# The last norm's statistics and roots taken batch by batch inside the second attention

## The chip, the core and the metric

The kernel runs on one core of a Trainium2 chip. The metric is the time of one execution on the device, in microseconds. Three runs of the kernel before took 1903.3, 1903.0 and 1905.22 us; their median is 1903.3 us.

## What is computed

The reference is a decoder of two layers over 16 batches of 256 tokens with 128 features (x), and a context of 1601 rows for each batch. The first layer has a masked cross-attention with 16 heads and a mixture of 16 experts (four for each token). The second has a cross-attention with normalised queries and keys and two heads, then a shared expert and one of 32 routed experts for each token. Ahead of each part x goes through a layer norm without gain. The stretch that matters here:

```python
x = x + _L1_xattn_ref(ctx_1024, _layernorm(x, axis=-1), mask_BxS2_bk0, ...)
x = x + _L1_ffn_ref(_layernorm(x, axis=-1), ...)

def _layernorm(x, axis=-1, eps=1e-05):
    m = jnp.mean(x, axis=axis, keepdims=True)
    v = jnp.var(x, axis=axis, keepdims=True)
    return (x - m) / jnp.sqrt(v + eps)

# the start of _L1_ffn_ref
shared_out = _swiglu(x, shared_gate_w, shared_up_w, shared_down_w)
logits = x @ gate_w
topk_ids = jnp.argmax(logits, axis=-1)
topk_val = jnp.max(logits, axis=-1)
scores = jax.nn.sigmoid(topk_val)[:, None]
xs = x * scores
```

The second `_layernorm` is the norm that is changed. It works on x as the second attention leaves it.

## The kernel before

x stays in SBUF as 32 tiles (`x_sb`, NT = 32), each of 128 tokens (on the partitions) by 128 features. A batch has two tiles (QT = 2). The program is a row of functions, each with one block of code for each of the five engines. Within a function the engines run by themselves and wait for each other by semaphores; between two functions there is a barrier of all engines, so a function starts when the slowest engine of the one ahead is done. The order of an engine's instructions is the order in which the Python code issues them.

`l1_attention` (line 2027) is the second attention over the last window of 512 context rows and a batch's own 256 latent rows. It is written as a software pipeline over the 16 batches: in turn i, TensorE makes batch i's scores (`scores_of`, four pairs of head and tile), turns batch i-1's probabilities (`turn`), multiplies them with the values (`values`), and turns and projects batch i-2's heads. VectorE takes each score tile out of PSUM with its maximum (`reduce_one`, line 2202), moves every second group of turned probabilities (`move`, line 2220), divides the heads (`give_heads`, i-2), and adds the projection and the bias to x (`add_to_x`, i-3, lines 2247 and 2249). Then come the new maximum (`raise_max`), the next batch's mask and the rescaling. ScalarE takes the exponentials (`weigh`, line 2169) and moves the other groups (line 2153). GpSimd has no work in this function.

`layer_norm` (line 130) is the norm. It is called as "ln3" for the last norm, with `gate` as the weights of the projection behind it, and works in four parts of eight tiles. For each part, VectorE takes eight statistics (`bn_stats`, line 165) and merges them into mean and variance (`bn_aggr`, line 168), and adds epsilon (line 170). GpSimd raises this to the power -0.5 (line 189). VectorE makes the shift (line 173) and scales one tile of each four (line 177), ScalarE the three others (line 198). TensorE turns four tiles at a time (line 217), ScalarE moves them to SBUF (line 203), and TensorE multiplies each with the gate's weights into the logits (line 224). VectorE takes the next part's statistics ahead of the shift and the scaling of the part before. SyncE issues the loads of the routed experts' weights (line 158) in the same function.

Behind it are `l1_route` (the choice of an expert and the place of each token), `l1_shared` (the shared expert, and the rows sent to a sorted buffer in memory), a wait for the weights, and `l1_routed`.

## Time and profile before

| | us |
|---|---|
| median of three runs | 1903.3 |
| the profiled execution, its own time | 1906.04 |
| the profiled execution, span from first to last instruction | 1904.4 |
| TensorE busy | 1621.2 |
| VectorE busy | 1024.6 |
| ScalarE busy | 866.9 |
| GpSimd busy | 321.2 |

The profiled execution's own time is 1.6 us above its span, which leaves out what lies ahead of the first instruction and behind the last one. PE is TensorE, PEld its weight loads, DVE VectorE, ACT ScalarE, POOL GpSimd, SP SyncE. In a timeline a row holds the start, the time to the end of its last instruction, the engine and line, what is written and read, how many instructions are merged, and in brackets for how long the engine was idle and who released it. Instructions of one engine overlap a little in their records, so eight of them can take less than eight times one.

### The profile page before, as it was taken

The page shows a single profiled execution, that of the slowest core. Times are in us where ns is not written, and L with a number is a line of the kernel's source. Part 1 is how long each engine was busy: PE and PEld are TensorE (multiplying, and loading weights), DVE is VectorE, ACT ScalarE, POOL GpSimd, SP SyncE. Part 2 cuts the span into 40 slices and gives each one's busy share as a digit, 9 for nine tenths or more (in the row PEclk, how much of TensorE's full clock was granted, in tenths as well). Part 3 has the DMA queues.
Part 4 walks back from the last instruction along what each step waited for, and adds up shares of the span by engine and source line. Part 5 has one row for each costly group of instructions (what it writes and reads, how often), then busy time and mean ns, then how long its engine had stood idle before and what let it go on. Part 6 is the DMA issues. An engine that isn't in the chain of part 4 may idle for free. (4 is left out here: it accounts for less than half of the span.)

```text
span 1904.4 us, 35796 instructions
## 1 busy us (share of the span) xinstructions
PE 1621.2 (85%) x10907; PEld 1059.6 (56%) x11005; DVE 1024.6 (54%) x3347; ACT 866.9 (46%) x1301; POOL 321.2 (17%) x556
## 2 busy tenths in 40 slices
PE   3369999998999999669999999999764999977597
PEld 2134444444444444356777777777563888864364
DVE  6547667666766766533444434444454565644343
ACT  4236555565555556523444444444252444443132
POOL 2211111111111111102010000000141000011545
PEclk9689999999999999758999999999887999967799
DMA  2434333344433332311101111111001111152322
GB/s 86 95 65 61 49 48 57 58 59 59 58 48 49 57 57 31 90 17 46 51 33 50 37 47 50 39 45 39 13 1 33 51 39 45 37 210 73 108 79 71
DMA packets 91959, 106.62 MB, mean 56 GB/s; under 512 B 11912, under 2 KB 74554, under 8 KB 90742
## 3 DMA queue, kind: packets, MB, share of 16 engines
q1 hardware_dynamic: 80886, 86.35, 21.8%
q10 hardware_dynamic: 7808, 11.54, 1.7%
q0 software_dynamic: 3072, 6.44, 1.0%
q8 instruction: 87, 1.43, 0.4%
q14 instruction: 106, 0.87, 0.2%
HBM read 71.39 MB, written 33.95 MB: 55 GB/s over the span
## 5 line engine op out<-in xcount | busy, mean ns | idle before, releaser
L938 DVE CUSTOM_DVE_ANT_0 masked<-ps_s,mask_bf 128x512 bf16<-128x512 f32 x512 | 344.6, 690 | 151.9 <-PE ps_s L617 69.4
L1451 DVE SCALAR_TENSOR_TENSOR x_sb<-e_ps_y,weight,x_sb 128x128 f32 x512 | 144.3, 344 | 281.6 <-PE e_ps_y L1269 281.6
L1269 PEld LDWEIGHTS e_ps_y<-w,e_hid 128*128 128x128 f32 x2048 | 248.2, 192 | 57.4 <-issue 34.4
L1269 PE MATMUL e_ps_y<-w,e_hid 128*128 128x128 f32 x2048 | 249.3, 275 | 0.0
L1369 ACT ACTIVATE e_hid<-e_ps_h,b 128x512 f32<-128x512 f32 x256 | 173.8, 687 | 165.0 <-PE e_ps_h L1256 159.7
L617 PE MATMUL ps_s<-k_st,q_st 128*128 128x512 bf16 x416 | 160.0, 385 | 70.9 <-DVE m_win L938 42.1
L1256 PE MATMUL e_ps_h<-xlnT,w 128*128 x448 | 210.8, 593 | 0.0
L641 PE MATMUL ps_p<-q_st,k_st 128*128 128x256 bf16 x1048 | 201.1, 274 | 0.0
L830 ACT ACTIVATE probsT<-ps_p 128x1024 f32<-128x1024 f32 x130 | 133.0, 1023 | 89.1 <-PE ps_p L641 88.3
L830 ACT ACTIVATE xln<-ps_p 128x1024 f32<-128x1024 f32 x132 | 135.1, 1024 | 81.9 <-PE ps_p L641 81.1
L641 PEld LDWEIGHTS ps_p<-q_st,k_st 128*128 128x128 bf16 x1048 | 103.0, 98 | 85.3 <-issue 1.3
L617 PEld LDWEIGHTS ps_s<-k_st,q_st 128*128 128x128 bf16 x512 | 49.9, 97 | 154.1 <-DVE m_win L938 93.4
L637 PE MATMUL ps_p<-maskT,ident_bf 128*128 128x512 bf16 x320 | 121.6, 380 | 3.5 <-issue 2.7
L1256 PEld LDWEIGHTS e_ps_h<-xlnT,w 128*128 128x128 f32 x448 | 76.5, 191 | 53.5 <-issue 53.5
L2202 DVE CUSTOM_DVE_ANT_0 b_scores<-b_ps_s,b_neg 128x768 f32<-128x768 f32 x64 | 61.1, 955 | 76.4 <-PE b_ps_s L2083 76.4
L824 ACT ACTIVATE q_st<-ps_p 3x1024 bf16<-3x1024 f32 x65 | 65.9, 1014 | 78.2 <-PE ps_p L628 78.1
L650 PE MATMUL ps_o<-probsT,v 128*9 128x256 f32 x1056 | 81.7, 381 | 5.7 <-ACT oT L806 1.0
L650 PE MATMUL ps_o<-xln,v 128*9 128x256 f32 x1056 | 81.6, 381 | 4.7
L2082 PE MATMUL b_ps_s<-b_kT,qbd 128*128 128x512 f32 x128 | 67.3, 608 | 17.4 <-DMA b_kT<-kT_scratch 17.4
L552 POOL TENSOR_TENSOR a_passed<-a_zeros 128x1 f32<-128x1 f32 x64 | 12.3, 193 | 397.5 <-DVE neg_m L960 284.7
L637 PE MATMUL ps_p<-mask_kept,ident_bf 128*128 128x512 bf16 x204 | 78.7, 386 | 0.0
L2111 PE MATMUL b_ps_o<-b_v,xln 128*128 128x64 f32 x512 | 66.7, 273 | 0.0
(331 smaller groups left out, 2564.8 us busy)
## 6 DMA issues: line engine op xcount, KB each, us to landing
k_st<-k_parts SPq DMA_DIRECT2D x128, 128.0 KB
sorted_x<-e_empty SPq DMA_DIRECT2D x16, 528.0 KB
xln<-sorted_x SPq DMA_DIRECT2D x24, 264.0 KB, 2.9
k_parts<-key_parts SPq DMA_DIRECT2D x16, 384.0 KB
q_st<-q_parts SPq DMA_DIRECT2D x32, 192.0 KB
ctx_sb<-in_ctx SPq DMA_DIRECT2D x17, 256.0 KB, 15.0
e_rows<-in_ctx SPq DMA_DIRECT2D x16, 256.0 KB, 3.1
v_scratch<-e_v_out ACTq DMA_DIRECT2D x16, 256.0 KB, 2.0
```

The source lines that it names most:

```text
L617: pe.matmul(ps_s[j % 2][:], q_st[:, half, h, t * P:(t + 1) * P], k_st[:, half, h, :], start=True, stop=True).then_inc(sem["s_ps"], 1)
L637: pe.matmul(bank, ident_bf[:], mask[:, k, :].unsqueeze(1).broadcast_to([P, 2, S]), start=True, stop=False)
L641: mm = pe.matmul(bank[:, c, :], k_st[:, half, h, k * P:(k + 1) * P], q_st[:, half, h, :], start=False, stop=(c == 1))
L650: mm = pe.matmul(ps_o[32 * i:32 * i + DV, quad % 2, :], v[:, half, k, h, :], probsT[quad % 2][:, k, i, :], start=(k == 0), stop=(k == KT - 1),
L830: act.activation(probsT[quad % 2][:, k].rearrange("p (a h) q -> p a (h q)", a=2), ps_p[step % 2][:], ACT.Exp, scale=SCALE0).then_inc(sem[" ...
L938: dve.tensor_tensor_reduce(masked[:, j % 2, :], ps_s[j % 2][:], mask_bf[:, j // 4, wi, :], 1.0, NO_MAX, ALU.add, ALU.max, m_win[:, c:c + 1 ...
L1256: mm = pe.matmul(ps_h[e % 2][:, half, :], w1[:, e, half * P:(half + 1) * P], xlnT[:, bass.ds(c * CH, CH)], start=True, stop=True)
L1269: mm = pe.matmul(ps_y[e % 2][:, t, :], hid[:, e % 2, half, t * P:(t + 1) * P], w2[:, e, half, :], start=(half == 0), stop=(half == 1))
L1369: act.activation(hid[:, e % 2, half, :], ps_h[e % 2][:, half, :], ACT.Gelu, bias=b1[:, e, half:half + 1]).then_inc(h_sb, 1)
L1451: dve.scalar_tensor_tensor(x_t, ps_y[e % 2][:, t, :], w_t, x_t, ALU.mult, ALU.add).then_inc(y_added, 1)
L2082: pe.matmul(ps_s[n % 2][:, 0:W], q, kT[:, half, :], start=True, stop=True)
L2111: mm = pe.matmul(ps_o[:, half, t, h, :], probsT[:, f, :], value, start=(k == 0), stop=(k == TILES1 - 1))
```

## The change

A new function, `scale_and_turn`, stands in the place of `layer_norm` for the last norm. It is given the mean and the reciprocal root of all 32 tiles. VectorE makes the shift in one instruction over 32 tiles and scales three tiles of each four; ScalarE scales the fourth, and moves a group as soon as it has scaled one tile of the next. TensorE's work and SyncE's loads are the same.

The mean and the roots are made in `l1_attention`. In turn i, behind the third reduction and move (j == 2), VectorE takes the statistics of batch i-3, whose x was finished one step ahead (`take_stats`: two statistics, two merges, one addition). GpSimd gets a part of its own, one power of 128x2 for each batch. `mv_all` and `rstd_all` are two small tiles that live across both functions. The other two norms are as before.

```diff
+def scale_and_turn(nc, tag, src, dst, mean, rstd, tiles, transposed, ident, logits, weights, loads):
...
+        @block.vector
+        def _(dve):
+            dve.scalar_tensor_tensor(shift[:], mean, -1.0, rstd[:], ALU.mult, ALU.mult).then_inc(shifted, 1)
+            dve.wait_ge(shifted, 1)
+            for g in range(GROUPS):
+                for t in range(4 * g, 4 * g + 3):
+                    dve.tensor_scalar(dst[:, t, :], src[:, t, :], rstd[:, t:t + 1], shift[:, t:t + 1], ALU.mult,
+                                      ALU.add).then_inc(normed, 1)
+            dve.wait_ge(normed, 3 * GROUPS)
+            dve.wait_ge(projected, GROUPS)
+
+        @block.scalar
+        def _(act):
+            act.wait_ge(shifted, 1)
+            for g in range(GROUPS + 1):
+                if g < GROUPS:
+                    t = 4 * g + 3
+                    act.activation(dst[:, t, :], src[:, t, :], ACT.Identity, bias=shift[:, t:t + 1],
+                                   scale=rstd[:, t:t + 1]).then_inc(normed_act, 1)
+                if g:
+                    act.wait_ge(turned, g)
+                    act.activation(transposed[:, (g - 1) * 4 * P:g * 4 * P],
+                                   pt[(g - 1) % 2][:].rearrange("p t q -> p (t q)"), ACT.Copy).then_inc(moved, 1)
...
+        @block.tensor
+        def _(pe):
+            for g in range(GROUPS + 1):
+                if g < GROUPS:
+                    pe.wait_ge(normed, 3 * (g + 1))
+                    pe.wait_ge(normed_act, g + 1)
+                    if g >= 2:
+                        pe.wait_ge(moved, g - 1)
+                    for t in range(4):
+                        mm = pe.transpose(pt[g % 2][:, t, :], dst[:, 4 * g + t, :], ident[:])
+                    mm.then_inc(turned, 1)
+                if g:
+                    pe.wait_ge(moved, g)
+                    for t in range(4 * g - 4, 4 * g):
+                        mm = pe.matmul(logits[:, t, :], transposed[:, t * P:(t + 1) * P], weights[:], start=True, stop=True)
+                    mm.then_inc(projected, 1)
...
@@ in l1_attention @@
+            def take_stats(b):
+                dve.wait_ge(sem["x_done"], b + 1)
+                for t in range(QT):
+                    s.mark(dve.bn_stats(x_stats[:, t, :], x_sb[:, b * QT + t, :]))
+                s.settle()
+                for t in range(QT):
+                    s.mark(dve.bn_aggr(mv_all[:, b * QT + t, :], x_stats[:, t, :]))
+                s.settle()
+                of = slice(b * QT, (b + 1) * QT)
+                dve.tensor_scalar(x_var[:, of], mv_all[:, of, 1], EPS, None, ALU.add).then_inc(sem["var_ready"], 1)
+
...
                     if j == 1 and in_range(i - 3):
                         add_to_x(i - 3)
+                    if j == 2 and in_range(i - 3):
+                        take_stats(i - 3)
...
+        @block.gpsimd
+        def _(pool):
+            pool.memset(expo[:], -0.5).then_inc(sem["expo_set"], 1)
+            pool.wait_ge(sem["expo_set"], 1)
+            for b in range(B):
+                pool.wait_ge(sem["var_ready"], b + 1)
+                of = slice(b * QT, (b + 1) * QT)
+                pool.tensor_tensor(rstd_all[:, of], x_var[:, of], expo[:], ALU.pow).then_inc(sem["rstd_ready"], 1)
+            pool.wait_ge(sem["rstd_ready"], B)
...
-                layer_norm(nc, "ln3", x_sb, sent[:, :, 0:E], NT, xlnT, ident, gate_logits, gate,
-                           [(wgu_loaded, wgu_loads), (wd_loaded, wd_loads)])
+                scale_and_turn(nc, "ln3", x_sb, sent[:, :, 0:E], mv_all[:, :, 0], rstd_all, NT, xlnT, ident, gate_logits,
+                               gate, [(wgu_loaded, wgu_loads), (wd_loaded, wd_loads)])
```

The order of VectorE's instructions in the attention's loop before, from the second move of a turn to the new maximum (ISA is the reduction of a score tile and the read of its maximum):

```order
L2220 COPY xln<-b_ps_t 128x512
L2247 TENSOR_TENSOR x_sb<-x_sb,b_ps_h 128x256
L2249 TENSOR_TENSOR x_sb<-x_sb,bout 128x256
L2202 ISA b_scores,b_m_src<-b_ps_s,b_neg 128x768
L2202 ISA b_m_src 128x1
L2220 COPY xln<-b_ps_t 128x512
L2202 ISA b_scores,b_m_src<-b_ps_s,b_neg 128x768
L2202 ISA b_m_src 128x1
L2208 TENSOR_TENSOR b_m_new<-m_all,b_m_src 128x4
```

and in the changed kernel, the same stretch:

```order
L2285 COPY xln<-b_ps_t 128x512
L2312 TENSOR_TENSOR x_sb<-x_sb,b_ps_h 128x256
L2314 TENSOR_TENSOR x_sb<-x_sb,bout 128x256
L2267 ISA b_scores,b_m_src<-b_ps_s,b_neg 128x768
L2267 ISA b_m_src 128x1
L2285 COPY xln<-b_ps_t 128x512
L2320 BN_STATS b_x_stats<-x_sb 128x6 x2
L2323 BN_AGGR mv_all<-b_x_stats 128x2 x2
L2326 TENSOR_SCALAR b_x_var<-mv_all 128x2
L2267 ISA b_scores,b_m_src<-b_ps_s,b_neg 128x768
L2267 ISA b_m_src 128x1
L2273 TENSOR_TENSOR b_m_new<-m_all,b_m_src 128x4
```

Three groups now stand between the third move and the fourth reduction; all else keeps its order.

VectorE from the last batch's addition to x into the norm before (the branches are where one function ends and the next begins):

```order
L2247 TENSOR_TENSOR x_sb<-x_sb,b_ps_h 128x256
L2249 TENSOR_TENSOR x_sb<-x_sb,bout 128x256
L2032 UNCONDITIONAL_BRANCH
L160 UNCONDITIONAL_BRANCH
L165 BN_STATS ln_stats<-x_sb 128x6 x8
L168 BN_AGGR ln_mv<-ln_stats 128x2 x8
L170 TENSOR_SCALAR ln_var<-ln_mv 128x8
L165 BN_STATS ln_stats<-x_sb 128x6 x8
```

and in the changed kernel:

```order
L2312 TENSOR_TENSOR x_sb<-x_sb,b_ps_h 128x256
L2314 TENSOR_TENSOR x_sb<-x_sb,bout 128x256
L2320 BN_STATS b_x_stats<-x_sb 128x6 x2
L2323 BN_AGGR mv_all<-b_x_stats 128x2 x2
L2326 TENSOR_SCALAR b_x_var<-mv_all 128x2
L2095 UNCONDITIONAL_BRANCH
L246 UNCONDITIONAL_BRANCH
L248 SCALAR_TENSOR_TENSOR ln_shift<-mv_all,rstd_all 128x32
L252 TENSOR_SCALAR sent<-x_sb,rstd_all,ln_shift 128x128 x24
L231 UNCONDITIONAL_BRANCH
```

The norm's own statistics are gone, the last batch's stand at the attention's end, and the 24 scalings follow the one shift.

## Rows read from the trace of the kernel before

**Rows 1.** The page: the span, and TensorE's busy time.
```profile
span 1904.4 us, 35796 instructions
...
PE 1621.2 (85%) x10907; PEld 1059.6 (56%) x11005; DVE 1024.6 (54%) x3347; ACT 866.9 (46%) x1301; POOL 321.2 (17%) x556
```

**Rows 2.** Windows by stage: stretch, length, busy us of each engine, clock, DMA.
```profile
1459.00:1684.00 225.00, 220.65 (x1499) 182.59 (x1497) 136.24 (x363) 96.88 (x208) 0.00 (x0) 1.00 0.14 38
...
1686.30:1716.80 30.50, 20.51 (x96) 19.63 (x96) 12.33 (x80) 13.87 (x32) 6.64 (x5) 0.50 1.03 362
1716.80:1739.10 22.30, 9.78 (x79) 5.84 (x80) 14.82 (x30) 10.97 (x34) 1.19 (x6) 0.73 0.19 70
```

**Rows 3.** Timeline of one attention batch: start, us, engine, line, operation [idle before].
```profile
1596.61 0.96 DVE L2202 CUSTOM_DVE_ANT_0 b_scores<-b_ps_s,b_neg 128x768 f32<-128x768 f32 x1 [0.26 <-PE b_ps_s L2083]
...
1603.73 1.04 PE L2094 MATMUL b_ps_t<-ident,b_scores 128*128 128x128 f32 x8
1604.07 0.96 DVE L2202 CUSTOM_DVE_ANT_0 b_scores<-b_ps_s,b_neg 128x768 f32<-128x768 f32 x1 [4.74 <-PE b_ps_s L2083]
1604.36 0.60 ACT L2153 ACTIVATE xln<-b_ps_t 128x512 f32<-128x512 f32 x1 [2.28 <-PE b_ps_t L2094]
```

**Rows 4.** Timeline from the attention's end through the last norm into the routing.
```profile
1684.37 0.42 DVE L2247 TENSOR_TENSOR x_sb<-x_sb,b_ps_h 128x256 f32<-128x256 f32 x1 [1.46 <-PE b_ps_h L2129]
1684.82 0.42 DVE L2249 TENSOR_TENSOR x_sb<-x_sb,bout 128x256 f32<-128x256 f32 x1
...
1686.33 1.64 DVE L165 BATCH_NORM_STATS2 ln_stats<-x_sb 128x6 f32<-128x128 f32 x8 [1.08 <-PEq L54]
...
1688.00 0.64 DVE L168 BATCH_NORM_AGGREGATE ln_mv<-ln_stats 128x2 f32<-128x6 f32 x8
...
1689.00 1.64 POOL L189 TENSOR_TENSOR ln_rstd<-ln_var,ln_expo 128x8 f32<-128x8 f32 x1 [2.61 <-DVE ln_var L170]
...
1691.38 2.42 ACT L198 ACTIVATE sent<-x_sb,ln_shift,ln_rstd 128x128 f32<-128x128 f32 x6 [7.96 <-DVE ln_shift L173]
1691.38 0.60 DVE L177 TENSOR_SCALAR sent<-x_sb,ln_rstd,ln_shift 128x128 f32<-128x128 f32 x2
...
1692.79 2.24 PE L217 MATMUL ln_pt<-ident,sent 128*128 128x128 f32 x8 [8.46 <-ACT sent L198]
...
1694.71 10.61 SPq L158 DMA_DIRECT2D wd<-in_L_ffn_routed_down_w  x1
...
1697.48 1.91 PE L224 MATMUL gate_logits<-gate,xlnT 128*128 128x32 f32 x8 [2.45 <-ACT xlnT L203]
...
1712.36 3.46 PE L224 MATMUL gate_logits<-gate,xlnT 128*128 128x32 f32 x16
...
1716.90 1.23 DVE L2349 TENSOR_REDUCE g_best<-gate_logits 128x32 f32<-128x1024 f32 x1 [16.78 <-PEq L54]
...
1719.67 1.22 DVE L2359 TENSOR_TENSOR g_mark<-g_mark,g_from_end 128x1024 f32<-128x1024 f32 x1
```

**Rows 5.** GpSimd's groups by shape: operation, count | busy us, mean ns.
```profile
L1746 POOL TENSOR_TENSOR l_rms<-l_ms,l_expo 128x16 f32<-128x16 f32 x8 | 23.2, 2914 | 22.9 <-DVE l_ms L1861 22.9
...
L1739 POOL TENSOR_TENSOR l_rstd<-l_var,l_expo 128x4 f32<-128x4 f32 x8 | 8.1, 1006 | 13.5 <-DVE l_var L1840 13.5
...
L552 POOL TENSOR_TENSOR a_passed<-a_zeros 128x1 f32<-128x1 f32 x64 | 12.3, 193 | 397.5 <-DVE neg_m L960 284.7 <-issue 112.7
```

**Rows 6.** Timeline: routing's end, and first rows fetched.
```profile
1735.12 1.23 DVE L2393 TENSOR_TENSOR g_places<-g_places,g_hot 128x1024 f32<-128x1024 f32 x1
...
1800.61 2.95 SPq L2546 DMA_DIRECT2D xln<-sorted_x  x6
```

**Rows 7.** The norm's lines one by one: duration ns min/median/max.
```profile
L165 DVE BATCH_NORM_STATS2 ln_stats<-x_sb x96: 273/277/295, 12.0 to 1696.4; 128x6 f32<-128x128 f32 x96
...
L177 DVE TENSOR_SCALAR sent<-x_sb,ln_rstd,ln_shift x8: 340/344/347, 1691.4 to 1699.8; 128x128 f32<-128x128 f32 x8
...
L198 ACT ACTIVATE sent<-x_sb,ln_shift,ln_rstd x24: 477/482/493, 1691.4 to 1705.2; 128x128 f32<-128x128 f32 x24
```

More of the change, by code:

```diff
@@ L2024, in _, with l1_attention @@
             each(dve, work)
[L2027 removed]
+def l1_attention(nc, x_sb, ident, mask, qbd, klT, vl, kT_dram, v_dram, wout, bout, probsT, m_all, l_all, acc_all,
+                 mv_all, rstd_all):
     mask_flat = mask.rearrange("b k -> (b k)")
@@ L2045, in l1_attention @@
             "m_loaded0 m_loaded1 k_loaded0 k_loaded1 v_loaded0 v_loaded1 neg_ready s_ps s_sb bias_ready alpha_ready "
-            "p_sb t_ps t_act t_dve o_ps acc_done heads_ready headsT_ps headsT_sb y_ps y_added x_done steps").split()}
+            "p_sb t_ps t_act t_dve o_ps acc_done heads_ready headsT_ps headsT_sb y_ps y_added x_done steps expo_set "
+            "var_ready rstd_ready").split()}
         block = st.enter_context(nc.Block())
```

20 lines of the change are left out of this document (18 added, 2 removed).

## The prediction

> **What bounds the kernel now.** I read the page first, then a table of busy time by stage, then the timelines of the three places that the change touches. The page shows TensorE busy for 1621.2 us of a span of 1904.4 [rows 1], but that share is no help by itself: the stages have different limits. In the table of stages [rows 2] the reader is to see two unlike ones. In the second attention (1459 to 1684 us) TensorE is busy for 220.65 of 225 us and VectorE for 136.24: TensorE sets the pace, VectorE has 89 us to spare. In the last norm (1686.3 to 1716.8) TensorE is busy for 20.51 of 30.5 us at a granted clock of 0.50, its lower level of 1.2 GHz. There ten microseconds are waits, and those are what the change is about.
>
> The timeline shows which waits [rows 4]. The norm's first instruction starts at 1686.33. VectorE takes eight tiles' statistics, GpSimd takes the roots, and TensorE's first transpose starts at 1692.79, 6.46 us after the norm's start. It then waits again for 2.45 us, until 1697.48, because ScalarE normalises six tiles before it moves the first turned group. From 1697.48 TensorE is packed, and the next function starts at 1716.90, that is 29.5 us of norm (to about 1715.82, the last matmuls being 3.46 us from 1712.36) and a change of function of 1.08 us. Everything behind it waits for it, so a microsecond taken from it comes off the end, unless a transfer is waited for instead.
>
> **Part 1: the norm becomes scaling and turning.** In the new function, VectorE's first instruction is one multiplication of 128x32. The rows bound it by 0.344 us for a scaling of 128x128 from above and by 0.07 for a merge that follows another (below) from under; I take 0.19, and 0.03 for the wait (the merges at 1688.00 start 0.03 behind the end of the statistics): both engines begin to scale 0.22 us after the start. VectorE now has three tiles of each four. Two of them take 0.60 us and one 0.344 [rows 4, 7], so they start 0.256 apart: the third ends at 0.22 + 2 x 0.256 + 0.344 = 1.08 us. ScalarE's one tile ends at 0.22 + 0.48 = 0.70 [rows 7]. TensorE started 0.14 us behind the third of the six ScalarE tiles in the trace (1691.38 + 2 x 0.388 + 0.482 = 1692.64, against 1692.79; 0.388 is (2.42 - 0.482)/5). So its first transpose starts at 1.08 + 0.14 = 1.22 us.
>
> Eight transposes took 2.24 us [rows 4], the tiles of the second group being ready in time (VectorE's sixth tile at 0.22 + 5 x 0.256 + 0.344 = 1.84, with the 0.14 at 1.98, while the first four transposes run to about 2.3). ScalarE's move of the first group, 0.60 us from about 2.4, is over at 3.0, since only two tiles are ahead of it now. The logits of the first group then start at 1.22 + 2.24 = 3.46 us. From there the packed part is the same instructions in the same order: in the trace it took from 1697.48 to 1715.82, 18.34 us, 2.45 for a group. VectorE needs 3 x 0.256 = 0.77 us for a group and ScalarE 0.39 + 0.60 = 0.99, both well under 2.45, so TensorE stays the limit. The function ends at 3.46 + 18.34 = 21.8 us, against 29.5: **7.7 us less**. The bounds: with all of the second wait (2.45) still there, 5.2; with a first transpose as soon as the shift is written, 8.7.
>
> SyncE issues the expert weights in both versions, from the start of the function. Its last issue starts at 1694.71 and takes 10.61 us [rows 4], so it is free 19.0 us behind the start: 2.8 us ahead of the new end of TensorE. It does not bind, but it is a floor.
>
> **Part 2: statistics inside the attention.** Each turn of the loop gets two statistics, two merges and one addition of epsilon on VectorE, between its third move and its fourth reduction, and one power of 128x2 on GpSimd. Eight statistics take 1.64 us, one 0.277 [rows 4, 7]: spacing (1.64 - 0.277)/7 = 0.195, two 0.47. Eight merges take 0.64 us; with the same 0.08 for the tail of the last, they stand 0.07 apart and two are 0.22. In the trace the merges end at 1688.64 and the power starts at 1689.00, so the addition and both handovers are 0.36. With 0.03 for each of two waits it is 0.75 + 0.36 = 1.11 us to the power's start, and no more than that delays VectorE.
>
> Behind it stand the fourth reduction, the new maximum, and ScalarE's exponentials. The fourth reduction started at 1596.61, after 0.26 us of waiting for TensorE [rows 3], so it is late by at most 0.85 us, and the exponentials with it. TensorE does the next batch's scores first and turns the first exponentials at 1603.73; ScalarE itself, done with all four, then waits 2.28 us for that, until 1604.36, and VectorE 4.74 us, until 1604.07 [rows 3]. The delay is swallowed by both. GpSimd did nothing in the attention [rows 2]. I cost the loop at **0**. If that cover were gone it would be 0.85 us in each of the 13 turns that have reductions as well as statistics, 11 us.
>
> At the end there is no cover for the last batch. The statistics of the last batch but one fit into the 1.46 us that VectorE waits [rows 4]. Those of the last follow the last addition to x, which ends at 1685.24 (1684.82 + 0.42): 1.11 us to the power's start, then the power. The trace has no power of 128x2. It has 128x4, 128x8 and 128x16 at 1.006, 1.64 and 2.914 us [rows 4, 5], which is a line of 0.158 to 0.160 us for each element on 0.38: so 0.69 us. That is the value I take; the bounds are 0.19 (GpSimd's operation on 128x1 of another kind [rows 5]) and 1.01. The change of functions behind it costs 1.09 as before (1685.24 to 1686.33), and up to 0.3 more if GpSimd's own wait shows. Sum: 1.11 + 0.69 = **1.8 us more** (1.3 to 2.4). [...]
>
> **Part 3: what comes after.** The routing starts 7.7 - 1.8 = 5.9 us earlier, the weights' transfers 1.8 us later. They were over at about 1721: the DMA share was 1.03 in the norm and 0.19 in the 22.3 us behind it [rows 2], which is 4.1 us at the full rate. Now they end at about 1723, and 12 us of the routing run beside them instead of 4. That costs nothing by the trace: a 128x1024 VectorE operation takes 1.22 us at 1719.67 beside the transfers, and 1.23 us at 1735.12 without them [rows 4, 6]. Nobody waits for the weights: the first rows are fetched at 1800.61 [rows 6], 80 us after they landed.
>
> **The sum.** 7.7 - 1.8 - 0 = 5.9 us. Against the profiled execution (span 1904.4, its own time 1906.0) that is a span of 1898.5 and a time of 1900.1. The median of the runs is 1903.3, 2.7 us below the profiled execution; I take the difference from it: **1897.4 us**. What can be told from no change is 0.2%, 3.8 us.
>
> **The rivals.**
> A, the clock. TensorE's granted clock is 0.50 through the norm [rows 2]. If it rose in the new function, which has no second wait, the packed part would shrink at most until SyncE's issues bind at 19.0 us: 2.8 us more, 1894.6 us. The Trainium skill, TensorE: Matmul & The Clock Gate, part 1, says that the gate throttles by default and that activity releases it; by that a packed TensorE would have the full clock. Against it: TensorE was packed from 1697.48 to 1715.82 and got 0.50 to the end [rows 2, 4]. Chance 0.06.
>
> B, the gain is given back behind the norm. The routing begins at the lower clock and ends at the higher (0.73 over the stage [rows 2]). Moved by 5.9 us, this rise and the ones behind it can come later in the work than before, and the end of the attention can cost its upper bound of 2.4 instead of 1.8. With 1.5 us for a later rise, the 0.6 of the bound, and 0.3 of GpSimd's wait, 3.5 us are left: 1899.8 us, no change that can be told. Chance 0.15.
>
> C, slower. VectorE's added work reaches TensorE in every turn. The place is the exponentials and the moves of turned scores, which TensorE's next steps wait for. It decides from a delay above the 2.28 us that ScalarE has to spare a turn (at most 0.85 is forecast); the kernel as a whole is slower from 2.28 + 5.9/13 = 2.7. That would need GpSimd and VectorE to hold each other up: if each of a turn's five new instructions stood for one power of 0.69, the delay would be 0.85 + 3.45 = 4.3 us, 2.0 over, and 13 turns would cost 26 us: 1923 us. For it: the two have never run side by side in this stage. Against it: in the norm they do, and VectorE's scaling takes 340 to 347 ns in all eight cases, with a power beside it (1691.38) or not [rows 4, 7]. Chance 0.04.
>
> **How the numbers follow.** The forecast has 0.75. Its own range is a gain of 3.8 to 7.5: 1895.8 to 1899.5. For 8 in 10 I reach into B and halfway to A: 1894.8 to 1900.8; the spread of the three runs before, 2.2 us, is no smaller than what the terms leave open. Faster by over 0.2% is all of A, and 0.70 of the forecast (0.05 of it falls just short): 0.76. No change is B and that 0.05: 0.20. Slower is C: 0.04.
>
> **What would show it.** In the profile after: TensorE's first transpose of the norm 1.2 us behind the function's start and no second wait; 21.8 us from start to last logits; a power of 128x2 at 0.69 us; the function starting 2.9 us behind the last addition to x; a period of 13.8 us for a batch, unchanged; the routing's VectorE steps as long as before. It is wrong if the period grows, if the weights' issues end the function, or if the routing's matmuls take longer by more than 2 us.

## The result and the profile after

| | median us | runs | lowest to highest |
|---|---|---|---|
| before | 1905.08 | 11 | 1902.31 to 1908.92 |
| changed | 1899.68 | 11 | 1896.26 to 1903.85 |

The runs alternate, and the ratio of the changed kernel to the kernel before is 0.9973 with a 95% interval of 0.9963 to 0.9983: 3.2 to 7.0 us faster, 5.1 in the middle. The forecast was 1897.4 us, in a range of 1894.8 to 1900.8. The three runs before that it stood on had a median 1.8 us below that of the eleven; 5.9 us off 1905.08 would be 1899.2. In a second set of rounds, on the chip of the first experiments, the ratio was 0.9979 (0.9966 to 0.9993; 12 runs), which is 1.3 to 6.5 us. Both intervals lie below one.

The changed kernel's page begins with its span; the second line is the busy time by engine (they answer [rows 1]):

```profile
span 1898.3 us, 35915 instructions
...
PE 1637.2 (86%) x11004; PEld 1061.4 (56%) x11005; DVE 1030.1 (54%) x3372; ACT 861.3 (45%) x1285; POOL 326.7 (17%) x568
```

TensorE seems busy for 16 us more than before (1621.2). That is no effect of the change: the first trace of the kernel before lacks 97 matmul records (10907 for 11005 weight loads), and its second trace has 11004 of them and 1635.4 us.

The same windows as [rows 2], for the attention, the norm and the routing of the changed kernel (stretch, length, busy us and instructions of PE, PEld, DVE, ACT, POOL, granted clock, DMA share, GB/s):

```profile
1459.00:1684.00 225.00, 221.12 (x1496) 182.50 (x1495) 147.15 (x435) 96.52 (x207) 9.95 (x14) 1.00 0.15 38
1689.40:1712.20 22.80, 20.14 (x96) 19.72 (x96) 6.43 (x25) 7.83 (x16) 0.00 (x0) 0.50 1.02 328
1712.20:1733.60 21.40, 9.45 (x80) 5.43 (x80) 14.82 (x30) 10.97 (x34) 1.20 (x6) 0.74 0.85 240
```

In the attention VectorE went from 136 to 147 us and GpSimd from nothing to 10, and TensorE's busy time stayed. The norm is 22.8 us long and not 30.5, at the same clock of 0.50; TensorE is busy for 20.1 of it where it was for 20.5 of 30.5. What left is its idle time. The DMA share of the routing rose from 0.19 to 0.85: the weights' transfers now run beside some 17 of its 21.4 us.

The loop, one batch in the changed kernel (the stretch of [rows 3]):

```profile
1596.85 0.68 DVE L2285 COPY xln<-b_ps_t 128x512 f32<-128x512 f32 x1
1597.46 0.47 DVE L2320 BATCH_NORM_STATS2 b_x_stats<-x_sb 128x6 f32<-128x128 f32 x2
1597.97 0.25 DVE L2323 BATCH_NORM_AGGREGATE mv_all<-b_x_stats 128x2 f32<-128x6 f32 x2
1598.25 0.17 DVE L2326 TENSOR_SCALAR b_x_var<-mv_all 128x2 f32<-128x2 f32 x1
1598.33 0.95 DVE L2267 CUSTOM_DVE_ANT_0 b_scores<-b_ps_s,b_neg 128x768 f32<-128x768 f32 x1
...
1605.26 0.96 DVE L2267 CUSTOM_DVE_ANT_0 b_scores<-b_ps_s,b_neg 128x768 f32<-128x768 f32 x1 [4.22 <-PE b_ps_s L2148]
...
1605.55 0.60 ACT L2218 ACTIVATE xln<-b_ps_t 128x512 f32<-128x512 f32 x1 [1.76 <-PE b_ps_t L2159]
```

VectorE's idle time before the first reduction went from 4.74 to 4.22 us and ScalarE's before its first move from 2.28 to 1.76, 0.52 us in both. The new maximum of a batch comes 14.34 us behind the one ahead of it once, in the first turn with statistics, and 13.81 to 13.82 us in every turn behind it, as before. A delay that is taken once and never again is one that an idle time swallows.

From the attention's last addition into the routing (the stretch of [rows 4]):

```profile
1686.15 0.42 DVE L2314 TENSOR_TENSOR x_sb<-x_sb,bout 128x256 f32<-128x256 f32 x1
1686.61 0.49 DVE L2320 BATCH_NORM_STATS2 b_x_stats<-x_sb 128x6 f32<-128x128 f32 x2
...
1687.66 0.70 POOL L2356 TENSOR_TENSOR rstd_all<-b_x_var,b_expo 128x2 f32<-128x2 f32 x1 [1.78 <-DVE b_x_var L2326]
...
1689.43 0.19 DVE L248 SCALAR_TENSOR_TENSOR ln_shift<-mv_all,rstd_all 128x32 f32<-128x32 f32 x1 [1.85 <-PEq L54]
...
1690.57 1.97 PE L281 MATMUL ln_pt<-ident,sent 128*128 128x128 f32 x8 [4.91 <-ACT sent L263]
...
1692.37 1.91 PE L286 MATMUL gate_logits<-gate,xlnT 128*128 128x32 f32 x8
...
1698.58 12.23 SPq L244 DMA_DIRECT2D wd<-in_L_ffn_routed_down_w  x1
...
1707.25 3.46 PE L286 MATMUL gate_logits<-gate,xlnT 128*128 128x32 f32 x16
...
1712.29 1.22 DVE L2437 TENSOR_REDUCE g_best<-gate_logits 128x32 f32<-128x1024 f32 x1 [16.39 <-PEq L54]
```

The power of 128x2 takes 0.70 us, and the function starts 2.86 us behind the end of the addition (1686.57). TensorE's first transpose is 1.14 us behind the start, its first logits 2.94, its end 21.28 (1710.71), the routing 22.86.

| stage, us in the profiled execution | before | changed | difference |
|---|---|---|---|
| start to the attention's first instruction | 1450.12 | 1451.62 | +1.50 |
| attention, to the last addition to x | 235.12 | 234.95 | -0.17 |
| from there to the norm's first instruction | 1.09 | 2.86 | +1.77 |
| norm, to the routing's first instruction | 30.57 | 22.86 | -7.71 |
| routing, to the shared expert's first matmul | 22.27 | 21.35 | -0.92 |
| shared expert, to the first fetched rows | 61.44 | 61.34 | -0.10 |
| the rest | 103.79 | 103.32 | -0.47 |
| span | 1904.4 | 1898.3 | -6.1 |

The first row is no effect that can be told: in fourteen profiled executions of this study the attention began between 1448.2 and 1454.9 us, the instructions ahead of it being the same.

### The profile page after: what moved, and what is told of

It reads as the page before. It is cut to its first block and busy times, and to the rows that moved or that the text cites. A ratio compares the mean times of both kernels' runs of the same rounds, so it can differ in the third digit from the quotient of the medians.

```text
span 1898.3 us, 35915 instructions
## 1 busy us (share of the span) xinstructions
PE 1637.2 (86%) x11004; PEld 1061.4 (56%) x11005; DVE 1030.1 (54%) x3372; ACT 861.3 (45%) x1285; POOL 326.7 (17%) x568
## 5 line engine op out<-in xcount | busy, mean ns | idle before, releaser
L679 PE MATMUL ps_s<-k_st,q_st 128*128 128x512 bf16 x512 | 196.8, 384 | 68.8 <-DVE m_win L1000 43.7
```

The costliest lines, as they stand in the source:

```text
L679: pe.matmul(ps_s[j % 2][:], q_st[:, half, h, t * P:(t + 1) * P], k_st[:, half, h, :], start=True, stop=True).then_inc(sem["s_ps"], 1)
```

## The experiments

"Function" below is the norm's; its stage runs from its first instruction to the routing's first.

**Nothing changed** (`rep_before`, `rep_after`). The two kernels again.

> The kernel before once more. Two theories on what the changed kernel's trace shows outside the changed stages: that the expert weights took 39.9 us to arrive (34.6 before), and that the second attention began 1.5 us later than before. Chance theory: both differ from one execution to the next, so this trace shows values other than 34.6 us and 1449.9 us too, and the norm stage (norm's first instruction to the routing's first) is 30.6 us again. Change theory: both come from the change, so this trace repeats 34.6 us and 1449.9 us within 0.3 us.

> The changed kernel once more. Waits theory: norm stage 22.9 us, last addition to x to the norm's first instruction 2.9 us, a batch of the attention 13.8 us, ratio to before about 0.997. Chance theory: the weights take another time to arrive than 39.9 us, and the attention starts at another time than 1451.4; change theory: both are repeated within 0.3 us. If SyncE's issues end the norm, the routing's first instruction stands some 1.45 us behind their end in this trace as in the first, and nearer to TensorE's end when the weights come faster.

Measured: before 1902.79 us in one run; changed 1903.71 us (12 runs) against 1906.84 for the kernel before (29 runs), the ratio given above. Before has a norm stage of 30.57 us in both profiles; the changed kernel 22.86 and 22.74, with 2.86 us ahead of it in both. The stages repeat to 0.12 us. The routing does not (22.27 and 22.42 before; 21.35 and 21.30 changed), nor the shared expert (61.44 and 59.80 before). What is read from the norm is firm, and from the stages behind it only to some 1.6 us. In the shared expert these 1.6 us go with the clock at its start: in the first 6.2 us of the stage the mean granted clock was 0.50 in the longer execution and 0.76 in the shorter one. The slower landing of the weights was repeated in the changed kernel (32.5 and 32.4 us for the last transfer, against 27.9 in both traces before); the start of the attention moved by 0.8 to 0.9 us from one trace to the next in both kernels.

**Half the change: the statistics alone** (`stats_only`). The attention of the changed kernel, the norm of before, which takes the statistics once more.

```diff
-                scale_and_turn(nc, "ln3", x_sb, sent[:, :, 0:E], mv_all[:, :, 0], rstd_all, NT, xlnT, ident, gate_logits,
-                               gate, [(wgu_loaded, wgu_loads), (wd_loaded, wd_loads)])
+                layer_norm(nc, "ln3", x_sb, sent[:, :, 0:E], NT, xlnT, ident, gate_logits, gate,
+                           [(wgu_loaded, wgu_loads), (wd_loaded, wd_loads)])
```

> The attention of the changed kernel, the norm of the kernel before with its own statistics. Waits theory: the loop costs nothing (13.8 us a batch), the end of the attention costs 1.8 us (2.9 us instead of 1.1 from the last addition to x to the norm's first instruction), the norm stage is 30.6 us: 1.8 us slower than before. Rival, the added work reaches TensorE: a batch takes 13.8 + 0.5 to 0.9 us, 7 to 12 us slower in all.

Measured: 1908.46 us, ratio 1.0008 (0.9993 to 1.0023). Attention 234.60 us, then 2.86 us to the function, whose stage is 30.57 us as before. So in the profile the cost of the part added to the attention is the 1.77 us at the end and nothing in the loop; the time agrees, and is too coarse to show it alone.

**The other half: the sharing alone** (`share_only`). The kernel before, with three tiles of each four scaled by VectorE and one by ScalarE, and the statistics left in the norm.

```diff
-                        dve.tensor_scalar(dst[:, 4 * g, :], src[:, 4 * g, :], rstd[:, 4 * g:4 * g + 1],
-                                          shift[:, 4 * g:4 * g + 1], ALU.mult, ALU.add).then_inc(normed, 1)
+                        for t in range(4 * g, 4 * g + 4 - by_act):
+                            dve.tensor_scalar(dst[:, t, :], src[:, t, :], rstd[:, t:t + 1],
+                                              shift[:, t:t + 1], ALU.mult, ALU.add).then_inc(normed, 1)
...
-                        for t in range(4 * g + 1, 4 * g + 4):
+                        for t in range(4 * g + 4 - by_act, 4 * g + 4):
```

> The kernel before, but in the last norm VectorE scales three tiles of each four and ScalarE one; statistics stay in the norm. It tells the two waits apart. Waits theory: the first (6.46 us to the first transpose) stays but for 0.4 us, the second (2.45 us) goes, norm stage 27.8 us instead of 30.6, the kernel 2.8 us faster. Rival, the whole 7.7 us comes from the statistics alone: the second wait is only moved, since VectorE is now short of time between its statistics, and the stage stays at 30 us or more.

Measured: 1906.46 us, ratio 0.9994 (0.9978 to 1.0010). The stage fell from 30.57 to 30.07 us only. The expectation missed, and the rival beside it held: the second wait is only moved, and the stage stays at 30 us or more. The timeline of this kernel's norm shows why:

```profile
1689.26 0.88 ACT L199 ACTIVATE sent<-x_sb,ln_shift,ln_rstd 128x128 f32<-128x128 f32 x2 [8.06 <-DVE ln_shift L173]
1690.18 1.97 PE L218 MATMUL ln_pt<-ident,sent 128*128 128x128 f32 x8 [7.97 <-ACT sent L199]
...
1693.43 0.88 ACT L199 ACTIVATE sent<-x_sb,ln_shift,ln_rstd 128x128 f32<-128x128 f32 x2 [3.29 <-DVE ln_shift L173]
1694.21 1.06 ACT L204 ACTIVATE xlnT<-ln_pt 128x512 f32<-128x512 f32 x2
1694.84 1.49 PE L225 MATMUL gate_logits<-gate,xlnT 128*128 128x32 f32 x6 [2.69 <-ACT xlnT L204]
```

ScalarE's two tiles of the first part are done early, but in its order the second part's tiles come next, and it waits 3.29 us for their shift, with the first turned group ready to be moved. VectorE, with four scalings more ahead of the second part's shift, lets ScalarE begin that part 9.23 us behind the function's start, where before it was 8.20 (1694.53). So taking scalings from ScalarE does not remove the second wait (2.45 us before, 2.69 here) while the statistics stand in the norm and ScalarE's order holds the move behind the next part. The sharing alone is worth 0.5 us. The new function with ScalarE's old share, the missing corner of the four, was not run, so what the sharing adds once the statistics are gone is not shown.

**How wide is the loop's cover?** (`stats_x5`, `stats_x3`). Each batch's statistics and merges five and three times over, same result:

```diff
+                for more in range(5):
+                    if more:
+                        s.mark(dve.tensor_scalar(x_var[:, of], mv_all[:, of, 1], EPS, None, ALU.add))
+                        s.settle()
```

> The changed kernel with the statistics, merges and addition of each batch taken five times over; the root is taken once. It tests the cover in the loop. Cover theory: in the changed kernel ScalarE still waits 1.76 us for TensorE in a batch and VectorE 4.22. Four repeats add about 4 x 0.98 = 3.9 us of VectorE, so VectorE's wait is nearly gone and ScalarE's would be 2.2 us short: a batch grows from 13.8 to about 16, 13 batches 28 us, and the end of the attention by 3.9 us. Rival, everything that VectorE gets extra reaches TensorE from the first microsecond: 3.9 us in each batch, 17.7, 51 us in all. Rival, VectorE alone counts: the batch stays at 13.8, since 4.22 is more than 3.9.

> The changed kernel with every batch's statistics and aggregates taken three times over (same result): 1.96 us more of VectorE a batch, half of what the fivefold one had. Theory 1 (ScalarE's idle time of 2.28 us before its first move of a batch is the cover; the changed kernel uses 0.52 us of it): the delay is 2.5 us, 0.2 us more than the cover, so the attention grows by 13 x 0.2 = 2.6 us beside the 1.96 us at its end, and the function begins 4.8 us behind the last addition. Rival (every us of VectorE in the loop reaches TensorE, cover or no cover): 13 x 1.96 = 25 us more in the loop. The fivefold one grew by 22.7 us for 3.93 us more a batch, which is 1.75 us a batch; by a cover of 2.28 us it would be 2.2 us a batch, so the cover may be wider than the one idle time, and then this one grows by nothing at all.

One run each: 1923.48 and 1906.25 us. VectorE and its idle time in the threefold kernel, and then in the fivefold one, at the first reduction of two batches in a row:

```profile
1592.97 0.96 DVE L2267 CUSTOM_DVE_ANT_0 b_scores<-b_ps_s,b_neg 128x768 f32<-128x768 f32 x1 [2.20 <-PE b_ps_s L2148]
1606.78 0.96 DVE L2267 CUSTOM_DVE_ANT_0 b_scores<-b_ps_s,b_neg 128x768 f32<-128x768 f32 x1 [2.20 <-PE b_ps_s L2148]
```

```profile
1598.62 0.96 DVE L2267 CUSTOM_DVE_ANT_0 b_scores<-b_ps_s,b_neg 128x768 f32<-128x768 f32 x1 [0.44 <-PE b_ps_s L2148]
1613.59 0.96 DVE L2267 CUSTOM_DVE_ANT_0 b_scores<-b_ps_s,b_neg 128x768 f32<-128x768 f32 x1 [0.44 <-PE b_ps_s L2148]
```

The time from one batch's new maximum to the next gives the delay and what is left of it:

| | delay, seen once (us) | period after that (us) | attention to the last addition (us) |
|---|---|---|---|
| before | 0 | 13.82 | 235.12 |
| changed | 0.52 | 13.82 | 234.95 |
| threefold | 2.52 | 13.82 | 237.67 |
| fivefold | 4.54 | 14.97 | 257.65 |

(The delay is the one period that is longer: 14.34, 16.34 and 18.36, less 13.82.) So the cover holds for 2.52 us and fails at 4.54, where 1.15 us of it comes through each turn: an estimate of its width is 4.54 - 1.15 = 3.4 us, and not the 2.28 us of the one idle row. A delay that has used up ScalarE's first idle time is swallowed further by the next: in the threefold kernel ScalarE does not wait ahead of its first move of a batch, and waits 1.42 us instead of 1.57 ahead of its second. The threefold kernel's attention is 2.72 us longer nonetheless, 1.3 us in each of two of the last three turns, which have no scores. Its whole came out as expected by luck, by a sum that was wrong in both terms: 0 in the loop and not 2.6, 2.7 in the last turns and not 0; the 1.96 us more ahead of the function was right (4.87). The fivefold kernel grew by 22.7 us in the attention: 12 periods x 1.15 = 13.8, and 8.9 in the last turns. The 28 us expected of its loop were too many, as the cover is wider than 2.28 us. The rival, that every microsecond in the loop is paid, is out by both.

**Why are the weights late?** (`aligned`). In the changed kernel the weights' transfers took longer than before. `mv_all` and `rstd_all` take 256 + 128 bytes of each partition ahead of the weights' tiles, which puts these at an address that is no multiple of 256 (106368 = 415 x 256 + 128, where it was 105984 = 414 x 256). The edit puts the next 128 bytes in:

```diff
             a = Alloc(nc, st)
+            a.sb("pad3", [P, 32])
             xlnT = a.sb("xlnT3", [P, NT * P])
```

> The changed kernel with 128 unused bytes ahead of the last stage's tiles. The two new tiles (384 bytes) had moved the routed experts' weights in SBUF from an address that 256 divides (105984) to one it does not (106368); the pad puts them at 106496. Address theory: the weights' landing is 28 us for the last of the three transfers again (32.4 in both traces of the changed kernel), SyncE's last issue ends 19.0 us behind the norm's start instead of 21.3, and the routing starts 1.08 behind TensorE's last logits instead of 1.5, so the norm stage is 22.4 instead of 22.8: 0.4 us faster than the changed kernel. Rival, the slower transfers come from the work beside them: 32.4 and 21.3 stay.

Issues of the expert weights in the changed kernel (the last column is us from issue to landing), and below in this one:

```profile
wgu<-in_L_ffn_routed_gate_w SPq DMA_DIRECT2D x1, 4096.0 KB, 15.1
wgu<-in_L_ffn_routed_up_w SPq DMA_DIRECT2D x1, 4096.0 KB, 27.3
...
wd<-in_L_ffn_routed_down_w SPq DMA_DIRECT2D x1, 0.5 KB, 32.5
```

```profile
wgu<-in_L_ffn_routed_gate_w SPq DMA_DIRECT2D x1, 4096.0 KB, 13.9
wgu<-in_L_ffn_routed_up_w SPq DMA_DIRECT2D x1, 4096.0 KB, 24.7
...
wd<-in_L_ffn_routed_down_w SPq DMA_DIRECT2D x1, 0.5 KB, 27.4
```

Before they were 13.5 to 13.6, 24.0 and 27.9 us in two profiles, and 13.4, 25.0 and 28.0 in the kernel with the sharing alone, which lacks the two tiles. With the two tiles and no padding they were 14.9 to 15.1, 26.8 to 27.3 and 32.3 to 32.5 in four profiles of three kernels, one of which has the norm function of before (the threefold and the fivefold kernel: 14.3 to 14.4, 27.0 to 27.2 and 32.9 to 33.0). The padding alone takes them back to 13.9, 24.7 and 27.4, so it is the address. The Trainium skill, DMA: Bandwidth & Descriptors, How a descriptor splits into AXI transactions, says that a transaction that reads has to start at a 256-byte boundary, so that a descriptor which does not start there also fetches bytes ahead of its start that nobody uses. The page tells this of what is read; here it is the written side that is off the boundary, and the runs show a loss there too. SyncE is free 19.80 us behind the function's start and not 21.38. The stage, though, fell by 0.18 us only, to 22.68, and the time of 1900.43 us (ratio 0.9967, 0.9953 to 0.9981) can't be told from the changed kernel's. The expectation of 0.4 us missed: the routing still starts 1.40 us behind TensorE's end, where it was 1.58, and 1.08 before.

**The end of the attention** (`late_last`). The last batch's statistics and root are taken inside the function, beside its first groups, and its two tiles get their shift when the last group needs it.

```diff
-                    if j == 2 and in_range(i - 3):
+                    if j == 2 and 0 <= i - 3 < B - 1:
                         take_stats(i - 3)
...
             for g in range(GROUPS):
+                if g == 3:
+                    for t in range(QT):
+                        dve.bn_stats(stats[:, t, :], src[:, tiles - QT + t, :]).then_inc(counted, 1)
...
+                if g == GROUPS - 1:
+                    dve.wait_ge(root_ready, 1)
```

> The changed kernel, but the last batch's statistics and roots are taken inside the scaling function, between VectorE's third and fourth group, on VectorE and GpSimd, which have time there. Waits theory: the last addition to x to the norm's first instruction is 1.09 us again instead of 2.86, and the norm stage stays at 22.8: 1.8 us faster than the changed kernel, ratio to before about 0.996. Rival, the exposed end is not what it costs: the stage grows by as much, since TensorE waits for VectorE's groups.

```profile
1689.67 0.42 DVE L2340 TENSOR_TENSOR x_sb<-x_sb,bout 128x256 f32<-128x256 f32 x1
...
1691.21 0.19 DVE L251 SCALAR_TENSOR_TENSOR ln_shift<-mv_all,rstd_all 128x30 f32<-128x30 f32 x1 [1.11 <-PEq L54]
...
1697.69 0.15 DVE L265 SCALAR_TENSOR_TENSOR ln_shift<-mv_all,rstd_all 128x2 f32<-128x2 f32 x1
```

In its timeline the function starts 1.12 us behind the addition and not 2.86, the last batch's shift is made 6.5 us into the function beside TensorE's packed work, and the stage is 22.87 us as in the changed kernel. Of the added part's cost of 1.77 us, 1.74 are gone. The time: 1899.87 us (4 runs), ratio 0.9957 (0.9940 to 0.9973), which is too coarse to tell it from the changed kernel's by itself.

**The clock** (`warm_wd`). TensorE is at 0.50 through the norm in both kernels. The edits keep it busy where it was idle, with 11 extra matmuls (nine by 512 columns at the attention's end, two at the norm's start) whose results nothing reads; the padding is in, and the down weights are asked for inside the routing, so that SyncE's issues can't end the function.

```diff
+            def keep_warm(n):
+                pe.wait_ge(sem["s_sb"], B * PAIRS)
+                for more in range(n):
+                    pe.matmul(ps_s[0][:, 0:W], qbd[:, 0, 0:P], klT[:, 0:W], start=True, stop=True)
...
+                if i == B + 1:
+                    keep_warm(2)
                 if in_range(i - 2):
                     turn_heads(i - 2)
...
+            for more in range(2):
+                pe.matmul(warm[:], ident[:], src[:, 0:4, :].rearrange("p t e -> p (t e)"), start=True, stop=True)
```

> Tests the clock. The changed kernel with the pad, with the third weight transfer issued in the routing instead of the norm (so that SyncE does not bind), and with TensorE kept at work without use: three 128x512 matmuls in its waits at the end of the attention, six behind its last projection, and two at the start of the norm. Clock theory: the granted clock is 0.50 in the norm because TensorE stood idle ahead of it, so it now enters at 1.00 and stays there while packed: the packed part shrinks from 18.3 to 10 us or less, the kernel is 8 us faster. Rival, the norm's own mix of matmuls does not hold the clock: it enters at 1.00 and falls to 0.50 while TensorE is packed; gain 1 to 3 us. Third, the pause of one microsecond between functions is enough to lose it: 0.50 from the start, and no gain but the 0.4 of SyncE.

Measured: 1891.33 us, ratio 0.9917 (0.9901 to 0.9934). Its windows for the end of the attention, the norm and the routing:

```profile
1686.00:1690.60 4.60, 3.78 (x9) 1.33 (x7) 0.48 (x4) 0.00 (x0) 0.70 (x1) 1.00 0.00 0
1690.60:1704.00 13.40, 12.56 (x100) 11.23 (x100) 6.44 (x25) 7.82 (x16) 0.00 (x0) 1.00 0.96 330
1704.00:1727.40 23.40, 10.44 (x79) 6.00 (x81) 14.81 (x30) 10.97 (x34) 1.19 (x6) 0.65 0.97 351
```

The granted clock stays at 1.00 through the whole norm, a group takes 1.28 us and not 2.45, and the stage 14.22 us. Six of the extra matmuls stood behind the last projection and took 5.32 us there: the function started 5.11 us behind the addition, 2.25 late.

**The pieces together** (`best_none`, `best_a`, `best_b`). `best_none` has the late statistics, the padding and the down weights in the routing, and no extra matmul. `best_a` adds three: one before the last batch's heads are turned, one behind its projection, one at the norm's start. `best_b` has five.

```diff
+                if i == B + 1:
+                    keep_warm(1)
                 if in_range(i - 2):
                     turn_heads(i - 2)
...
+            keep_warm(1)
...
+            for more in range(1):
+                pe.matmul(warm[:], ident[:], src[:, 0:4, :].rearrange("p t e -> p (t e)"), start=True, stop=True)
```

> The changed kernel with three edits that were looked at before and none of the extra matmuls: the last batch's statistics beside the norm's first groups, 128 bytes put in ahead of the weights, the down weights asked for by SyncE inside the routing. It is the control for the two kernels beside it, and a test of what the gap between TensorE's last matmul of the norm and the first instruction of the routing depends on. Theory 1 (the gap is set by SyncE's issues, which end 0.1 us behind TensorE in the changed kernel): SyncE has 8 issues less and is free some 5 us before TensorE; the gap goes from 1.58 us back to 1.08 us, the stage from 22.86 to 22.4 us. Theory 2 (the gap belongs to the new function, whatever SyncE does): it stays at 1.4 to 1.6 us, the stage at 22.7 to 22.9 us. In both the function begins 1.1 us behind the attention's last addition and not 2.86 us, TensorE stays at 0.50 in its packed stretch and ends 21.3 us behind the function's start. Whole: 1.7 to 2.3 us below the changed kernel, near 1897.5 us by a profiled span near 1898.

> As the kernel beside it, and with three extra 512-column matmuls whose results nothing reads: one before the last batch's transposes of the heads, one behind its last projection, one at the start of the norm. In the earlier kernel with extra matmuls the eleven of them cost 2.25 us ahead of the function and some 0.7 us in it. Theory A (the norm's own mix of transposes and 32-column matmuls keeps the granted clock of 1.00 if TensorE enters it without having been idle, and three matmuls are enough to bridge the idle time): granted clock 1.00 through the whole norm, its groups 1.28 us apart and not 2.45, TensorE's end 12 us behind the function's start and not 21.3, the function's start 1.1 to 1.5 us behind the last addition; 9 us below the kernel beside it, near 1888 us. Theory B (what kept the clock up was the long stretch of eleven matmuls): the clock falls to 0.50 in the norm as in the changed kernel, TensorE ends 21.3 us or a little more behind the start, and the whole is within 1 us of the kernel beside it. Between them: the clock falls part of the way through, and the end lies between 12 and 21 us.

> As the one before, with five extra matmuls: two before the last batch's transposes of the heads, one before its projection, one behind it, one at the start of the norm. Theory A: the clock is kept as with three, so two more matmuls in TensorE's idle time bring nothing, and cost nothing or some tenths of a us; near 1888 us. Theory B: five are not enough either, within 1 us of the kernel without them. If three fail and five do it, the idle time ahead of the last projection is what decides.

| | median us (runs) | ratio to before | norm stage | TensorE's end behind the start | function behind the addition |
|---|---|---|---|---|---|
| `best_none` | 1896.40 (5) | 0.9943 (0.9930 to 0.9957) | 22.73 | 21.28 | 1.12 |
| `best_a` | 1887.61 (4) | 0.9897 (0.9882 to 0.9912) | 13.66 | 12.21 | 1.12 |
| `best_b` | 1888.55 (4) | 0.9908 (0.9893 to 0.9923) | 13.66 | 12.21 | 1.12 |

The window of the norm in `best_none`, and below in `best_a`:

```profile
1686.90:1709.70 22.80, 20.14 (x96) 19.72 (x96) 7.39 (x31) 7.85 (x17) 0.80 (x3) 0.50 1.01 352
```

```profile
1685.20:1698.80 13.60, 12.06 (x98) 10.72 (x98) 7.38 (x31) 7.83 (x16) 0.75 (x2) 1.00 0.96 333
```

TensorE's first transposes in `best_none`, and below, in `best_a`, its last two extra matmuls (L2229, L302; the first is at 1680.44) and its first groups:

```profile
1688.12 1.97 PE L307 MATMUL ln_pt<-ident,sent 128*128 128x128 f32 x8 [3.17 <-ACT sent L289]
```

```profile
1682.45 0.71 PE L2223 MATMUL b_ps_h<-wout,b_headsT 128*128 128x128 f32 x4 [0.47 <-ACT b_headsT L2261]
1683.00 1.02 PE L2229 MATMUL b_ps_s<-klT,qbd 128*128 128x512 f32 x2
1685.20 1.10 PE L302 MATMUL ln_warm<-x_sb,ident 128*128 128x512 f32 x2 [1.17 <-PEq L54]
1686.34 1.42 PE L310 MATMUL ln_pt<-ident,sent 128*128 128x128 f32 x8
1687.68 1.08 PE L315 MATMUL gate_logits<-gate,xlnT 128*128 128x32 f32 x8
```

Three matmuls are enough, and five bring nothing more that the intervals could show. `best_none` has TensorE idle for 3.17 us ahead of its first transpose and runs the norm at 0.50; `best_a` has it idle for 1.17 us ahead of the extra matmul there, and runs the same 32 transposes and 32 products with the gate's weights at 1.00. The extra matmuls cost nothing: the first transpose is at +1.14 us in both. The 9.07 us off the stage are 8.8 us in the medians. `best_a` has the lowest median here, 19.7 us (1.0%) below before.

The long idle time ahead of the norm is not where the clock was lost. Windows of `best_none` across the last projection (TensorE's last work in the attention, which starts at 1684.07):

```profile
1683.20:1684.40 1.20, 0.73 (x5) 0.49 (x5) 1.10 (x6) 0.38 (x1) 0.00 (x0) 1.00 0.00 0
1684.40:1685.60 1.20, 0.55 (x4) 0.25 (x2) 0.69 (x3) 0.00 (x0) 0.69 (x1) 0.54 0.00 0
```

The granted clock falls at 1684.5, within that projection, behind idle times of 0.97 us (ahead of the last heads' transposes) and 0.47 us (ahead of the projection), and before the 3.17 us have begun. In the six other kernels without extra matmuls whose attention ends as before or as in the changed kernel it falls there too, 0.1 to 0.6 us into the last projection. `best_a` fills the first of these idle times with an extra matmul and is still at 1.00 behind the projection (1682.7 to 1683.9). Which of the three it needs was not taken apart.

One sum is left open. By its two stages `best_none` is 7.8 us shorter than before; its time says 10.9 (8.2 to 13.4), which is 6 to 7 us below the changed kernel by the ratios, where 1.7 to 2.3 had been expected. `warm_wd` is some 3 us beyond its stages as well (12.3 by the stages, 15.8 by the ratio). No run here tells what these 3 us are.

The gap behind TensorE's end has two parts. In `best_none`, `best_a` and `best_b` SyncE's issues inside the function end 3.6 to 12.8 us ahead of TensorE, and the routing still starts 1.45 us behind it. So SyncE's issues are worth 0.1 to 0.2 us of the changed kernel's 1.58. All kernels with the new function have 1.40 to 1.59 us here, and all with the old one 1.08 or 1.09, whatever the attention. The other 0.3 us can be found in the traces, in the barrier itself. It is run by GpSimd, in short steps (L53 clears the function's semaphores). The kernel before, and below the changed one:

```profile
L53 POOLq DRAIN  x1: 83/83/83, 1716.3 to 1716.3; - x1
L53 POOLq EVENT_SEMAPHORE_RANGE_CLEAR  x1: 91/91/91, 1716.5 to 1716.5; - x1
```

```profile
L53 POOLq DRAIN  x1: 71/71/71, 1711.4 to 1711.4; - x1
L53 POOLq EVENT_SEMAPHORE_RANGE_CLEAR  x1: 67/67/67, 1711.8 to 1711.8; - x1
```

Between the end of the one step and the start of the next lie 0.03 us before and 0.34 us in the changed kernel. All profiles with the new function have such a pause of GpSimd and none with the old one has (in `late_last` and the three kernels above it is one step earlier, 0.37 us instead of 0.06). Why GpSimd pauses there the traces do not say; that it has no work in the function is no answer, since it has in `late_last`.

## Why the prediction came out, point by point

The two waits and their places were right, and the stages gave 7.71 - 1.77 = 5.9 us, as forecast. That the norm's term is right to 0.1 us is partly luck, as the third and fourth points show.

- **The loop at 0: right.** The period stayed, and the delay was 0.52 us, under the 0.85 forecast as the most. The threshold named for rival C, 2.28 us, was too low: 2.52 us was still swallowed.
- **The end of the attention, +1.8: right.** 1.09 us to the power's start (1.11 forecast), 0.70 for the power (0.69, from the line through three sizes), the function 2.86 us behind the addition (2.9). The line through the three rows held down to two elements.
- **The norm, -7.7: right in sum, with two terms off that cancel.** The first transpose came at 1.14 us (1.22), and eight transposes took 1.97 us and not 2.24: the 2.24 us of before held a stall of its own, since the second four waited there for ScalarE's sixth tile (1691.38 + 2.42 = 1693.80), and as it was taken over whole, the end was forecast at 21.8 us; it is 21.28. The other half microsecond was lost behind it, in the change of functions. That the two cancel is luck.
- **"It does not bind" failed.** SyncE's last issue was forecast free at 19.0 us, on the ground that the loads are the same instructions. It ended at 21.38 us, 0.1 behind TensorE. The loads are the same but their destination is not: 384 bytes moved it off a 256-byte boundary, and the issue took 12.23 us and not 10.61, starting later too. This cost 0.1 to 0.2 us here (`aligned`: 0.18). The change of functions was forecast at 1.08 us and took 1.58; the remaining 0.3 us are GpSimd's pause in the barrier, whose cause is open.
- **The weights by about 1723: wrong.** They ended at about 1729.3. Windows of 1 us of the changed kernel show it:

```profile
1727.00:1728.00 1.00, 1.00 (x9) 0.64 (x8) 0.00 (x0) 0.00 (x0) 0.00 (x0) 1.00 1.06 291
...
1729.00:1730.00 1.00, 0.00 (x0) 0.00 (x0) 0.96 (x3) 0.00 (x0) 0.00 (x0) 1.00 0.29 86
```

  The engines are as busy as before (1.06), and move 291 GB/s; in the last stretch of the transfers before, from 1716.8 to 1719, it was 386. So 17 us of the routing ran beside the transfers, and not 12. Nobody waited, so the step's conclusion held: the routing's VectorE work did not grow (14.82 us in both windows).
- **Rival A, the clock.** It did not rise, and the argument against it (TensorE was packed for 18.34 us at 0.50 and stayed there) was right for a TensorE that comes in at 0.50. The runs show the other side: when TensorE comes in at 1.00, the same instructions keep it. The Trainium skill, TensorE: Matmul & The Clock Gate, part 1, says that throttled is the default and that activity releases it. In `best_none` 20.14 us of busy time in 22.8 released nothing, so the measurement goes against the page here; `best_a` shows only that a clock of 1.00 was held, not that one was released. The floor of 19.0 us that was to limit the gain is gone once the down weights are asked for later.
- **Rival B, given back behind the norm.** Not seen. The routing was 0.9 us shorter, within the 21.1 to 22.6 us that it took over all profiles; which part of it runs at the lower clock differs from kernel to kernel, and no run here tells what decides that.

## What to carry to other kernels

When a wait shows in a stage, ask which engine's order holds it, not only which instruction was late: the sharing of the scaling without the rest of the change was worth 0.5 us of 7.7, as ScalarE had queued the next part's work ahead of the move that TensorE needed. A new small tile moves every tile behind it, so look at the addresses of the large DMA destinations before calling loads unchanged. Where TensorE runs a packed stretch at 0.50, look at the granted clock ahead of it for the place where it fell: a few matmuls in the idle times there can be worth more than the change that shortens the stretch. Three were worth 9 us here, and the change studied 5.

## What the runs showed of the hardware

- Two 4 MB loads into a tile that starts 128 bytes off a 256-byte boundary landed 14.3 to 15.1 and 26.8 to 27.3 us behind their issue (six profiles), and on the boundary 13.4 to 14.4 and 24.0 to 25.0 (eight); the smaller rows of the down weights issued behind them at 32.3 to 33.0 against 27.4 to 28.0.
- TensorE's clock at 0.50 did not rise in 18.34 us of packed work, in nine kernels; at 1.00, with the same instructions, it did not fall before their end, in three.
- The clock fell during a matmul stretch behind idle times of 0.97 and 0.47 us (`best_none`, 1684.5), and held through one of 1.17 us in `best_a`.
- Eight 128x128 transposes in a row: 1.97 us at 0.50, and 1.04 at 1.00 (`warm_wd`; the 1.42 of `best_a` hold a wait for VectorE's scaling). A group of four transposes and four 32-column products: 2.45 and 1.28 us.
- GpSimd's power of 128x2: 0.70 us; one of the changed kernel's sixteen took 0.89 (at 1678.48), and nobody waited for it.
- GpSimd's pause of 0.3 us within the barrier between two functions: in all nine kernels with the new function (0.34 or 0.37 us between two steps), in none of the three with the old one (0.03 and 0.06).
